# Embedding lookups by one-hot matmul: float32 one-hots and whole tables in place of a three-way bf16 split, ten tables instead of eight

### What is the reference?

```python
e = jnp.stack([tbl_0[ids[:, 0]], ..., tbl_25[ids[:, 25]]], axis=1)      # (2048, 26, 128)
combined = jnp.concatenate([dense_features[:, None, :], e], axis=1)
interactions = jnp.einsum('bfd,bgd->bfg', combined, combined)
z = jnp.concatenate([dense_features, interactions[:, _TRIU_I, _TRIU_J]], axis=1)
h = jnp.concatenate([z, r_dense_features], axis=1)                      # (2048, 607)
h = jnp.maximum(h @ W_top1 + b_top1, 0.0)                               # 512
h = jnp.maximum(h @ W_top2 + b_top2, 0.0)                               # 256
y = h @ W_top3                                                          # 1
```

### Which lines change?

Ten features are looked up and sixteen gathered, in groups of four, into 16 places. The looked-up tables are held in float32 as loaded, and the one-hots are float32, so a lookup is 8 matmuls instead of 24. The split of the tables and the early dense products with their buffer are gone: layer 1 takes the dense row as a fourth chunk for every tile. The order of lookups among the other work is laid out for ten.

```diff
-NHOT = 8
+NHOT = 10
...
-PLACES = 13
+PLACES = 16
...
-        parts = sb("parts", [P, NHOT, 3, VC, D], BF16)
-        onehot = sb("onehot", [P, RING, VC, WIDE], BF16)
+        table_sb = sb("table_sb", [P, NHOT, VC, D])
+        onehot = sb("onehot", [P, RING, VC, WIDE])
...
-        dense_1 = sb("dense_1", [P, M1, EARLY * P])
...
-            def look(k, table, halves=(0, 1)):
-
-                at = LOOK_AT[k] + table
-                for half in halves:
-                    if half == 0:
-                        wait(pe, s_x_hot, at - 1)
-
-                    if k == 0 or half == 0:
-                        pe.wait_ge(s_hot, 2 * at + 1 + half if k == 0 else 2 * at + 2)
-                    for part in range(3):
-                        if k == 0 and half == 0 or k == 1 and half == 0 and part == 2:
-                            pe.wait_ge(s_part[part], table + 1)
-                        for v in range(half * VH, half * VH + VH):
-                            last = pe.matmul(p_hot[:, at % 2, 0:WIDE], parts[:, table, part, v, :], onehot[:, at % RING, v, :],
-                                             start=(half == 0 and part == 0 and v == 0),
-                                             stop=(half == 1 and part == 2 and v == VC - 1))
-                    if half == 1:
-                        last.then_inc(s_looked, 1)
+            def look(k, table):
+
+                at = NHOT * k + table
+                wait(pe, s_x_hot, at - 1)
+                if k == 0:
+                    pe.wait_ge(s_table[table], 16)
+                pe.wait_ge(s_hot, at + 1)
+                for v in range(VC):
+                    last = pe.matmul(p_hot[:, at % 2, 0:WIDE], table_sb[:, table, v, :], onehot[:, at % RING, v, :],
+                                     start=(v == 0), stop=(v == VC - 1))
+                last.then_inc(s_looked, 1)
...
-                chunks = K1 if BATCHES[b][0] >= EARLY else KP
...
-                    for c in range(chunks):
+                    for c in range(K1):
...
             pe.wait_ge(s_ident, 1)
-            for g in range(FIRST[1]):
-                if g < NFIRST:
-                    look(0, g)
-                turn(0, g)
-                if g >= 2:
-                    dense_part(g - 2)
-            for table in range(FIRST[1], NFIRST):
+            for table in range(NHOT):
                 look(0, table)
-                dense_part(table - 2)
-            for i in range(NFIRST - 2, len(DENSE_PARTS)):
-                dense_part(i)
+                if table % 2 == 1 and table // 2 < FIRST[1]:
+                    turn(0, table // 2)
...
-            for n in range(2):
-                first_rest(n)
-                make_hot(0, n, (0,))
-                last_part(n)
-                make_hot(0, n, (1,))
+            made = make_hot_until(0, NHOT + RING)
```

More of the change, by code:

```diff
@@ L34 @@
 SLOT_FEATURE = [0] + [f + 1 for f in FETCHED] + [f + 1 for f in LOOKED]
-NFIRST = 8
 def groups_of(t):
     slots = list(range(1, 1 + NFETCH))
[L42 to L46, removed]
+    return [slots[a:a + PER_GROUP] for a in range(0, NFETCH, PER_GROUP)]
 GROUPS = [(t, slots) for t in range(TILES) for slots in groups_of(t)]
 FIRST = [[t for t, _ in GROUPS].index(t) for t in range(TILES)] + [len(GROUPS)]
-PLACES = 13
+PLACES = 16
 ROWS_AT = [16 * sum(len(s) for _, s in GROUPS[i % PLACES:i + 1:PLACES]) for i in range(len(GROUPS))]
-PER_PAIR = [NFIRST] + [NHOT] * (TILES // 2 - 1)
-LOOK_AT = [sum(PER_PAIR[:k]) for k in range(TILES // 2 + 1)]
+STEP = NHOT // 2
 RING = 4
-VH = VC // 2
 XT = 4
@@ L77 @@
 LOADS = 5
-EARLY = 8
-WIDE_PART = 512
-DENSE_PARTS = [(j, m) for j in range(EARLY * P // WIDE_PART) for m in range(M1)]
 BATCHES = [(t, t + 1) for t in range(0, TILES - 2, 2)] + [(TILES - 2,), (TILES - 1,)]
@@ L113, in build @@
         emb = sb("emb", [P, PLACES, PER_GROUP, D])
-        parts = sb("parts", [P, NHOT, 3, VC, D], BF16)
-        onehot = sb("onehot", [P, RING, VC, WIDE], BF16)
+        table_sb = sb("table_sb", [P, NHOT, VC, D])
+        onehot = sb("onehot", [P, RING, VC, WIDE])
         xt = sb("xt", [P, XT, ROW])
-        stage = emb[:, PLACES - 4:PLACES, :, :].rearrange("p (k c) f d -> p k (c f) d", k=2)
         late = sb("late", [P, NJ * SLOTS + KP * WIDE + M2 * WIDE])
-        rest = late[:, 0:2 * VC * D].rearrange("p (k c d) -> p k c d", k=2, c=VC)
         turned = late[:, 0:NJ * SLOTS].rearrange("p (j g) -> p j g", j=NJ)
@@ L153, in build @@
         s_w1 = sem("s_w1")
[L154 to L159, removed]
+        s_table = [sem(f"s_table{n}") for n in range(NHOT)]
         s_hot = sem("s_hot")
@@ L211, in load_ids_hot @@
                 if k >= 2:
-                    sp.wait_ge(s_hot, 2 * LOOK_AT[k - 1])
+                    sp.wait_ge(s_hot, NHOT * (k - 1))
                 sp.dma_start(ids_16[:, k % 2, :, :].rearrange("p n s -> p (n s)"),
@@ L216, in load_table @@
             def load_table(n):
[L217 to L220, removed]
+                sp.dma_start(table_sb[:, n, :, :],
+                             hot_tables[n].rearrange("(p c) d -> p c d", c=VC)).then_inc(s_table[n], 16)
             def load_dense(half):
@@ L231, in _ @@
             sp.dma_start(ids_sb[:, 0, :], ids[:, 0, :]).then_inc(s_ids[0], 16)
+            load_ids_hot(0)
             load_table(0)
-            load_ids_hot(0)
             load_table(1)
+            sp.dma_start(ids_sb[:, 1:TILES, :], ids[:, 1:TILES, :]).then_inc(s_ids[1], 16)
+            for n in range(2, 6):
+                load_table(n)
+            load_dense(0)
+            for n in range(6, NHOT):
+                load_table(n)
+            load_ids_hot(1)
             sp.dma_start(w1_sb[:, KP, :], w1a).then_inc(s_w1ab, 16)
             sp.dma_start(w1b_sb, w1b).then_inc(s_w1ab, 16)
[L237 to L243, removed]
             load_dense(1)
-            for n in range(6, NHOT):
-                load_table(n)
             loads = [(w1_sb[:, 0:KP, :], w1p.rearrange("(c p) n -> p c n", p=P)),
@@ L274, in gather @@
                     pool.wait_ge(s_turned, i - PLACES + 1)
-                if i == PLACES - 4:
-                    pool.wait_ge(s_rest, NHOT)
                 for n, slot in enumerate(slots):
@@ L324, in gram @@
                     pe.wait_ge(s_x_fetch, FIRST[t + 1])
-                    pe.wait_ge(s_x_hot, LOOK_AT[t // 2 + 1])
+                    pe.wait_ge(s_x_hot, NHOT * (t // 2 + 1))
                     pe.wait_ge(s_x_dense, t + 1)
@@ L340, in turn_pairs @@
                 wait(pe, s_pe, t)
-                if t == 0:
-                    pe.wait_ge(s_dense_1, len(DENSE_PARTS))
                 if t < TILES - 1:
@@ L367, in layer1 @@
                 else:
-                    pe.wait_ge(s_x_hot, LOOK_AT[-1])
+                    pe.wait_ge(s_x_hot, NHOT * (TILES // 2))
                 if (b, part) == (0, 0):
                     pe.wait_ge(s_weights, 16 * LOADS)
-                    pe.wait_ge(s_dense_1, len(DENSE_PARTS))
+                    pe.wait_ge(s_dense[0], 16)
+                    pe.wait_ge(s_w1, 1)
                 for at, m in enumerate(PARTS[part]):
-                    for c in range(chunks):
+                    for c in range(K1):
                         rhs = pairs_t[:, c, 0:n] if c < KP else dense_sb[:, P * BATCHES[b][0]:P * BATCHES[b][0] + n]
                         last = pe.matmul(layer1_bank(b, part)[:, at * n:at * n + n], w1_sb[:, c, bass.ts(m, P)], rhs,
-                                         start=(c == 0), stop=(c == chunks - 1))
+                                         start=(c == 0), stop=(c == K1 - 1))
                 last.then_inc(s_l1, 1)
@@ L451, in _ @@
                     gram(t - 1, 1)
+                    look(k, 2)
                     if t >= 3:
@@ L454, in _ @@
                     turn(t, 2)
-                    look(k, 2)
-                    turn(t, 3)
+                    look(k, 3)
                     if t >= 3:
                         layer1((t - 3) // 2, 1)
-                    look(k, 3)
-                    for g in range(4, FIRST[t + 1] - FIRST[t]):
-                        turn(t, g)
+                    turn(t, 3)
+                    look(k, 4)
                 else:
-                    look(k, 4)
+                    look(k, 5)
                     turn(t, 0)
                     gram(t - 1, 0)
-                    look(k, 5)
+                    look(k, 6)
                     turn(t, 1)
@@ L470, in _ @@
                     gram(t - 1, 1)
+                    look(k, 7)
                     turn(t, 2)
@@ L473, in _ @@
                         layer3(t // 2 - 2)
-                    look(k, 6)
+                    look(k, 8)
+                    turn_pairs(t - 2, t // 2 - 1)
                     turn(t, 3)
-                    turn_pairs(t - 2, t // 2 - 1)
-                    look(k, 7)
+                    look(k, 9)
                     turn_pairs(t - 1, t // 2 - 1)
-                    turn(t, 4)
             t = TILES - 1
@@ L516, in copy, with make_hot @@
```

(105 more changed lines are left out.)

### What did one profiled run look like?

One profiled execution on the slowest core, in us unless ns is written; L12 is line 12 of the kernel. 1 busy time (PEld: TensorE's weight loads), 2 busy tenths in 40 slices (PEclk: granted clock), 3 DMA queues, 4 the chain that ended last, 5 costly groups with the idle time before them and its releaser, 6 DMA issues.

```text
span 627.3 us, 14530 instructions
## 1 busy us (share of the span) xinstructions
PE 433.6 (69%) x6420; PEld 339.7 (54%) x6420; DVE 169.2 (27%) x663; ACT 140.4 (22%) x301; POOL 286.5 (46%) x295
## 2 busy tenths in 40 slices
PE   4684004776768495786948586695948778599878
PEld 3361002554647374574837465483737666488767
DVE  5871002131314223230413223131322314122102
ACT  4750002120203112130302112030212203023222
POOL 7887771363545536263544626354552636400000
PEclk9897556786969789795969879695978969699899
DMA  7832110120111201011110201012110111100000
GB/s 260 275 126 71 54 51 8 28 78 28 40 35 31 79 20 46 24 42 61 39 39 23 84 18 47 28 36 68 36 42 16 46 27 40 30 9 4 2 2 2
DMA packets 13824, 31.32 MB, mean 50 GB/s; under 512 B 5561, under 2 KB 6210, under 8 KB 13762
## 3 DMA queue, kind: packets, MB, share of 16 engines
q0 software_dynamic: 9216, 18.89, 10.3%
q1 hardware_dynamic: 4546, 11.50, 5.4%
HBM read 30.36 MB, written 0.01 MB: 48 GB/s over the span
## 4 chain that ended last, share of the span: by engine, by line
PE 58%; issue 22%; another core or an unknown queue 11%; POOL 3%; ACT 3%; DMA 1%; DVE 0%
PE p_hot L315 25%; PE pgram L331 14%; PE ph L375 7%; PE p_fetch L299 4%; PE pmix L386 4%; POOL emb L279 3%; ACT xt L633 1%; PE pmix L394 1%; DMA emb<-tbl,ids_sb 1%; PE pmix L348 1%; ACT h L696 1%; PE pmix L358 0%; ACT parts L633 0%; ACT dense L633 0%
## 5 line engine op out<-in xcount | busy, mean ns | idle before, releaser
L279 POOL DMA_INDIRECT emb<-tbl,ids_sb x288 | 285.7, 992 | 263.0 <-PE p_fetch L299 160.6
L315 PE MATMUL p_hot<-onehot,parts 128*128 128x256 bf16 x1536 | 214.8, 300 | 24.9 <-issue 14.9
L539 DVE TENSOR_SCALAR onehot<-ids,row_of 128x256 bf16<-128x256 int16 x512 | 109.5, 298 | 349.1 <-PE p_hot L315 212.4
L315 PEld LDWEIGHTS p_hot<-onehot,parts 128*128 128x128 bf16 x1536 | 161.9, 108 | 72.5 <-issue 38.4
L331 PE MATMUL pgram<-xt 128*32 128x26 f32 x4096 | 89.5, 205 | 106.3 <-issue 105.4
L331 PEld LDWEIGHTS pgram<-xt 128*32 128x32 f32 x4096 | 66.4, 121 | 132.6 <-issue 130.3
L633 ACT ACTIVATE xt<-p_hot 128x256 f32<-128x256 f32 x64 | 41.6, 651 | 335.3 <-PE p_hot L315 215.3
L633 ACT ACTIVATE xt<-p_fetch 128x512 f32<-128x512 f32 (+1 forms) x80 | 52.5, 658 | 54.3 <-PE p_fetch L299 49.4
L299 PE MATMUL p_fetch<-ident,emb 128*128 128x128 f32 x288 | 46.3, 280 | 7.5 <-DMA emb<-tbl,ids_sb 7.5
L375 PE MATMUL ph<-late,w_sb 128*128 128x256 f32 (+1 forms) x180 | 43.4, 386 | 0.6 <-ACT h L696 0.6
L299 PEld LDWEIGHTS p_fetch<-ident,emb 128*128 128x128 f32 x288 | 34.5, 143 | 11.3 <-DMA emb<-tbl,ids_sb 8.3
(11 more groups left out here) (56 smaller groups left out, 126.2 us busy)
## 6 DMA issues: line engine op xcount, KB each, us to landing
emb<-tbl,ids_sb POOLq DMA_INDIRECT x288
emb<-tbl SPq DMA_DIRECT2D x8, 512.0 KB
ids<-ids_hot SPq DMA_DIRECT2D x8, 512.0 KB
dense_sb<-dense_t SPq DMA_DIRECT2D x2, 512.0 KB, 6.5
w_sb<-w1p SPq DMA_DIRECT2D x1, 768.0 KB
w_sb<-w SPq DMA_DIRECT2D x1, 512.0 KB
w_sb<-w1a SPq DMA_DIRECT2D x1, 256.0 KB
h<-w1b SPq DMA_DIRECT2D x1, 256.0 KB
```

Source lines behind the costliest of these rows:

```text
L279: pool.indirect_dma_start(out=emb[:, i % PLACES, n, :], out_offset=None, in_=tables[f], in_offset=bass.IndirectOffsetOnAxis(ap=ids_sb[:, t ...
L315: last = pe.matmul(p_hot[:, at % 2, 0:WIDE], parts[:, table, part, v, :], onehot[:, at % RING, v, :], start=(half == 0 and part == 0 and v ...
L539: last = dve.tensor_scalar(onehot[:, at % RING, v, :], ids_16[:, k % 2, table, :], row_of[:, v:v + 1], None, ALU.is_equal)
```

### How long did it take before?

| what | us |
|---|---|
| median of 3 runs (lowest, highest) | 620.97 (619.39, 631.13) |
| the profiled execution, its own time | 629.1 |
| its span in the profile | 627.3 |
| TensorE busy, matmuls | 433.6 (69%) |
| TensorE busy, weight loads | 339.7 (54%) |
| VectorE busy | 169.2 (27%) |
| ScalarE busy | 140.4 (22%) |
| GpSimd busy | 286.5 (46%) |

### What happened to the run time?

The edit cost 11.1% of the run time.

The kernel after took 692.86 us (median of 10 runs, 689.06 to 695.13), the kernel before 628.05 us (median of 10, 619.39 to 631.13). The ratio is 1.111, with a 95% interval of 1.106 to 1.116: 64.8 us slower. The profiled executions have spans of 686.8 and 627.3 us, 59.5 us apart.

The account below looks back on a forecast made before the run. It took TensorE as the path, with much time lost to instructions arriving late while GpSimd issues gathers. 621 + 127 (lookups) - 4 (transposes) - 110 (stalls and clock) + 2 (start) gave about 636 us; predicted 632, range 580 to 680.

Parts of the forecast that it names:

- The 219 us: Behind the first 100 us: stalls and low clock, 521 us there against an estimated 302 us of work at full clock.
- the 636 us that were stated: Whole kernel: sum of the forecast's terms, 621 + 127 - 4 - 110 + 2; the forecast then took 632 us.
- The price of the lookups: TensorE's lookups: sixteen float32 records take about 3.8 us, 1.0 us more each; 80 instead of 64 add 127 us.
- the row that was scaled: Trace row of twelve 256-column float32 records taking 2.86 us, from which sixteen were put at about 3.8 us.
- The early dense products and the fewer transposes: TensorE: dense products return as layer 1 matmuls, about plus or minus nothing; 32 fewer transposes, about minus 4 us.
- The stalls that were to come back: Gram bursts: fewer instructions over longer lookups let supply run ahead; half the stall and low-clock loss returns, about minus 110 us.
- the low clock cost the lookups less: Lookups behind Gram: with fewer stalls the clock falls less often; a lookup behind a stalled Gram took 4.57 us.
- The other side: Whole kernel: supply, not work, sets the pace; longer lookups absorb nearly all stalls, about 575 us; faster by over 2%: 0.34.
- the long gap: Start, TensorE idle over 60 to 86 us during unbroken gathers: stays and grows a little with sixteen places, about 2 us.

### Why was the prediction wrong?

The main cause of the outcome: the change puts about 100 us more of TensorE's work on the path, and wins back only about 35 us of what the gathers cost (the gathers are the indirect DMAs that GpSimd issues for the features that aren't looked up). A lookup in float32 holds TensorE for 3.45 us instead of 2.62, and there are 80 of them instead of 64. With most gathers taken out of both kernels (80 of 288 and 64 of 256 left), so that TensorE is 90 to 93% busy, they took 397.4 and 498.1 us, one execution each: the change costs 100.7 us when little hides it, and TensorE's busy time differs by 106.5 us. With all gathers the kernels took 627 to 628 and 692.9 us, so the gathers that were taken out cost 230 us before and 195 us after. 101 less 35 is 66, against the measured 64.8 us; that is the same four times put another way and no check of its own.

**What limits the kernel.** The prediction said that TensorE is the path but loses some 219 us to stalls and a low clock while GpSimd issues gathers. That was right: taking most gathers out saved 230 us with the same instructions on TensorE, and raised the mean granted clock from 0.83 to 0.996 of full speed. The size was put somewhat high. The 219 us were those behind 100 us, against an estimated 302 us of work; from the first half of Gram on (53.43 us there) the kernel with few gathers took 342 us, and the kernel before (from 108.00 us) 519, a difference of 177 us. The other 55 us lie at the start. The terms add up to the 636 us that were stated; for the step from there to 632 no reason was given.

**The price of the lookups.** It was put at 127 us, from 1.0 us more for each and 80 times 3.8 us against 64 times 2.79. The direction was right, the size 19 us too large. From start to next start a lookup is 3.45 and 2.62 us, which gives 108 us. Some 12 of the 19 us come from the row that was scaled: twelve records of layer 1 right behind a half of Gram, 2.70 us from start to next start, where the next twelve of layer 1 (342.06 to 344.65 us) took 2.59, the pace of the lookups. The rest is that a line's duration runs to the modelled end of its last matmul, which overlaps with the next. The early dense products and the fewer transposes were small, as said. A matmul of 256 columns takes 0.43 us in float32 (3.45 over 8) and 0.109 us in bf16 (2.62 over 24), a ratio of 3.95. The Trainium skill, page "FP8 and Floating Point Precision", section "TensorE Precision Notes", says that true FP32 takes four passes through the array; the traces agree. So three bf16 parts cost three quarters of one float32 product.

**The stalls that were to come back: the step that failed.** The prediction took half of the 219 us back, 110 us, since a lookup now has 32 instructions instead of 48 over a longer time, so that "the supply can run ahead" of the Gram bursts. It was 35 us: by the profiles 51 us behind the first half of Gram, less 10 us lost at the start. The timelines show why the idea is wrong. A half of Gram (128 records) isn't slow or fast by how much work came before it; it is slow while gathers run beside it. In all seven kernels a half with no gather beside it took 1.29 us (all but the last two pairs of halves, which stall for 2.0 to 3.1 us a pair with no gather near, for a reason that wasn't looked into), with one 2.5 to 2.6, with two 3.2 to 4.0, with four about 7, with seven or eight 10.4 to 13.5 us. Behind more than 20 us of long lookups and layers a half of the kernel after still ran only 46 of its records at once, because the transposes just ahead of it free a place and release four gathers, the first of which starts 0.34 us after the half does. Beside the long lookups, four gathers cost nothing: two lookups in a row took 7.07 us with them and without. The number of gathers that run beside halves of Gram, counted in the timelines, goes with the Gram line's idle time, about 1 us for each:

| kernel | gathers beside Gram | Gram line's idle time, us |
|---|---|---|
| before | 109 | 106.3 |
| before, with float32 lookups and no split | 104 | 105.5 |
| before, with few gathers | 21 | 21.4 |
| after | 80 | 77.7 |
| after, with half-width lookups | 110 | 108.1 |
| after, with 8 places | 94 | 90.8 |
| after, with few gathers | 18 | 17.7 |

So the float32 lookup alone left the stalls as they were, although 54 us of TensorE time were added around them, and the kernel became 24 us slower: six to eight gathers still ran beside twelve of its halves. The whole change brought no half more than four, and the 29 us are those gathers. Whether the fewer gathers, their groups of four or the new order did that wasn't separated. Nor did the low clock cost the lookups less, as the prediction expected: their matmuls were busy for 32 us more with all gathers than with few before the change (214.8 against 182.4), and for 43 us more after it (337.9 against 294.9).

**The other side was not far-fetched, but false.** It said that the supply sets the pace and the lookups' length goes under it. With seven of a lookup's eight matmuls cut to half their columns, 120 us less work with the same instructions, the kernel after took 625.7 us, 67 less. Work counts at about half its price here: the rest turns up as stalls, since shorter lookups leave more gathers to run beside Gram, and Gram's idle time rose from 77.7 to 108.1 us.

**The start.** The prediction left the long gap as it was and allowed 2 us. The first Gram came 13 us later (121.15 against 108.00 us): the kernel before had done all eight lookups of the first pair of tiles ahead of the gap, the kernel after four of ten. It isn't the main cause: with 8 places for gathered rows instead of 16 the first Gram came 43.5 us earlier, and the kernel was still 8.0% slower than the kernel before (673.5 against 622.2 us).

By what means a gather holds up TensorE isn't shown: the runs with few gathers take away GpSimd's instructions and the traffic of the rows together. What the traces show is that TensorE waits for nothing that the profile shows ("issue"), that five or so records of Gram come every 0.72 us while gathers run, and that this goes when the gathers go.

### What carries over to other kernels?

Price a change of matmuls from start to next start at full clock, and don't credit it with stalls unless the trace shows what ends them: here a burst of small matmuls was slow for as long as gathers ran beside it, however much work came before it. Count what runs beside the stalled instructions. Four gathers beside two long lookups cost nothing, four beside a burst cost 5.7 us, so the place in TensorE's order of the transposes that release gathers looks worth moving away from the bursts; no run here tried it. A product that needs float32 in one operand, with exact one-hots in the other, is cheaper on TensorE as three bf16 products (2.62 us) than as one float32 product (3.45 us). Gathers that run beside TensorE can be the larger item: leaving out about three quarters of them took 195 to 230 us off, where the form of the lookup moved 24 us. Those runs leave the features out, though, and bring them in by no other way.

### What was not expected of the hardware?

Signals of TensorE seem to come late during the first run of gathers. ScalarE's copies of the first three lookups (xt<-p_hot) and VectorE's one-hots, in the kernel after in order of time:

```profile
13.71 0.64 ACT L532 ACTIVATE xt<-p_hot 128x256 f32<-128x256 f32 x1 [11.69 <-PE p_hot L280]
...
36.10 0.64 ACT L532 ACTIVATE xt<-p_hot 128x256 f32<-128x256 f32 x1 [21.75 <-remote]
...
47.31 0.68 ACT L532 ACTIVATE xt<-p_fetch 128x512 f32<-128x512 f32 x1 [10.56 <-remote]
...
91.40 0.64 ACT L532 ACTIVATE xt<-p_hot 128x256 f32<-128x256 f32 x1 [43.42 <-remote]
91.41 2.19 DVE L467 TENSOR_SCALAR onehot<-ids,row_of 128x256 f32<-128x256 int16 x8 [52.97 <-remote]
```

The matmuls of the third lookup stand at 17.40 to 21.02 us. ScalarE, which waits for nothing else there, copies its result at 91.40 us, though it had been idle since 47.99 us, and VectorE, which waits for the same lookup, went on at 91.41 us. The last gather of the run had been issued at 86.52 us. Whether the matmuls really ended when the records say, or their signal was held up, can't be told from the trace.

The instruction queue of the kernel after moved 49 packets and 0.80 MB, 16 KB each. The Trainium skill, page "Runtime: NRT & Kernel Launch", section "Instruction fetch mechanics", says that the instruction memory is a FIFO refilled in blocks of 16 KiB, 256 instructions, and that the cost of crossing a block is mostly hidden. The size agrees. From 560 to 620 us, with four gathers left, TensorE is busy for 60.00 of 60 us, so any crossing there was hidden. In the stretch from 121 to 560 us all 22 halves of Gram stall, each with gathers beside it; whether late refills are what they wait for, no run here shows.
